# One kernel, another order: the opening steps of a fused attention and expert layer re-sequenced on five engines

## What was changed

The same steps stand in another order in the lists of the five engines for the first two rows. No step is added, taken out or altered. The helper functions and the loop are as they were.

```diff
--- before.py
+++ after.py
@@ -347,46 +347,46 @@
                 sp.wait_ge(ko_mm, u - 1)
                 load_c(u // 2, u % 2)
 
+            stage_in(0)
+            sp.dma_start(sign[:, :], sign_c).then_inc(const_in, 16)
             load_whole(0, 0, 2)
-            sp.dma_start(sign[:, :], sign_c).then_inc(const_in, 16)
             sp.dma_start(plain[:, :, :], plain_c.rearrange("p (n l) -> p n l", l=L)).then_inc(const_in, 16)
-            stage_in(0)
             stage_in(1)
             stage_in(2)
+            load_whole(1, 2, 6)
             stage_in(3)
-            load_whole(1, 2, 6)
+            load_c(0, 1)
             stage_in(4)
-            load_c(0, 1)
+            reload_c(2)
             stage_in(5)
             stage_in(6)
+            sp.dma_start(res[:, 0, :], row_of(x, 0)).then_inc(res_in[0], 16)
             stage_in(7)
             stage_in(8)
+            load_x(1)
             stage_in(9)
-            load_x(1)
-            sp.dma_start(res[:, 0, :], row_of(x, 0)).then_inc(res_in[0], 16)
             stage_in(10)
-            reload_c(2)
             stage_in(11)
             stage_in(12)
             stage_in(13)
             stage_in(14)
+            stage_in(15)
             reload_c(3)
-            stage_in(15)
             stage_in(16)
             stage_in(17)
             stage_in(18)
             stage_in(19)
             stage_in(20)
+            stage_in(21)
             load_x(2)
-            stage_in(21)
             stage_in(22)
+            stage_in(23)
             reload_c(4)
-            stage_in(23)
+            reload_c(5)
             stage_in(24)
             stage_in(25)
             stage_in(26)
             stage_in(27)
-            reload_c(5)
             stage_in(28)
             sp.wait_ge(job_mm, RES_STAGED)
 
@@ -566,50 +566,50 @@
             turn_staged(1)
             turn_staged(2)
             query(0)
-            turn_staged(3)
             pe.wait_ge(whole_in[1], 16)
             odd_key(0)
+            turn_staged(3)
+            even_key(1)
             turn_staged(4)
             first_corr(0)
             query(1)
             turn_staged(5)
             turn_staged(6)
-            even_key(1)
             odd_key(1)
             turn_weights(0)
             turn_staged(7)
+            transform_weights(0)
             turn_staged(8)
-            transform_weights(0)
+            first_corr(1)
             turn_staged(9)
+            even_key(2)
             turn_staged(10)
-            first_corr(1)
-            even_key(2)
             turn_staged(11)
             query(2)
             attended(0, 11)
+            odd_key(2)
             turn_staged(12, 1)
+            turn_staged(13)
             turn_weights(1)
-            turn_staged(13)
             turn_staged(14, 1)
+            turn_staged(15)
+            transform_weights(1)
+            turn_staged(16, 1)
+            turn_staged(17)
             first_corr(2)
-            turn_staged(15)
+            turn_staged(18, 1)
+            query(3)
             even_key(3)
-            turn_staged(16, 1)
-            transform_weights(1)
-            turn_staged(17)
-            query(3)
-            odd_key(2)
+            attended(1, 18)
             turn_weights(2)
-            attended(1, 18)
-            turn_staged(18, 1)
+            odd_key(3)
             turn_staged(19, 2)
-            transform_weights(2)
             turn_staged(20, 1)
-            odd_key(3)
             turn_staged(21, 2)
             turn_staged(22, 1)
+            transform_weights(2)
+            turn_staged(23, 2)
             first_corr(3)
-            turn_staged(23, 2)
             turn_staged(24, 1)
             pe.wait_ge(split_ready, 1)
             split_key(4)
@@ -788,65 +788,65 @@
                 xs = xa[:, u % 2 * CH:(u % 2 + 1) * CH]
                 norm(xs, xs, 0).then_inc(q_out, 1)
 
+            stage_hi(0)
             normalize(0)
-            stage_hi(0)
+            normalize(1)
             key_real(0)
             stage_hi(1)
             key_imaginary(0)
+            query_swapped(0)
             stage_hi(2)
-            query_swapped(0)
             stage_hi(3)
-            normalize(1)
+            key_real(1)
             stage_hi(4)
             odd_key_out(0)
+            exponentials(0)
+            key_imaginary(1)
             stage_hi(5)
-            exponentials(0)
             query_swapped(1)
+            weights_hi(0)
             stage_hi(6)
-            key_real(1)
-            weights_hi(0)
-            key_imaginary(1)
             stage_hi(7)
+            weights_swapped(0)
             stage_hi(8)
-            weights_swapped(0)
             stage_hi(9)
             stage_hi(10)
             normalize(2)
             key_real(2)
+            query_swapped(2)
             exponentials(1)
-            query_swapped(2)
+            odd_key_out(1)
             stage_hi(11)
             key_imaginary(2)
-            normalize(3)
             stage_hi(12)
             stage_hi(13)
+            weights_hi(1)
+            normalize(3)
             stage_hi(14)
-            odd_key_out(1)
             stage_hi(15)
-            weights_hi(1)
+            weights_swapped(1)
+            stage_hi(16)
+            stage_hi(17)
+            odd_key_out(2)
             exponentials(2)
-            stage_hi(16)
-            weights_swapped(1)
-            stage_hi(17)
+            stage_hi(18)
             key_real(3)
+            query_swapped(3)
             key_imaginary(3)
-            query_swapped(3)
             weights_hi(2)
-            odd_key_out(2)
-            stage_hi(18)
             stage_hi(19)
-            weights_swapped(2)
             stage_hi(20)
-            split_c_hi(4, 0, 2)
+            split_q_hi(4, 0, 2)
             stage_hi(21)
             stage_hi(22)
-            odd_key_out(3)
+            weights_swapped(2)
             stage_hi(23)
             stage_hi(24)
+            split_c_hi(4, 0, 2)
+            odd_key_out(3)
+            exponentials(3)
+            stage_hi(25)
             product_hi(2)
-            stage_hi(25)
-            split_q_hi(4, 0, 2)
-            exponentials(3)
             stage_hi(26)
             act.wait_ge(wo_mm, 3)
             act.wait_ge(split_ready, 1)
@@ -1006,21 +1006,21 @@
             scale_and_shift(0, 0, mv1, rstd1, ln1)
             query_terms(0)
             query_terms(1)
+            weight_terms(0)
             next_scale_and_shift(1)
-            weight_terms(0)
             sums(0)
+            constants_lo()
             query_terms(2)
-            constants_lo()
             weight_terms(1)
             sums(1)
+            next_scale_and_shift(2)
             query_terms(3)
+            split_q_lo(4, 0)
             weight_terms(2)
             split_c_lo(4, 0)
-            next_scale_and_shift(2)
             sums(2)
             scale_and_shift(1, 0, mv2, rstd2, ln2)
             product_lo(2)
-            split_q_lo(4, 0)
             def body(m, k, att, back, ffn, more):
                 i = 2 * m + k
                 j = i - 2
@@ -1196,52 +1196,52 @@
             statistics(xa, 0, 0, ln1_step, mv1)
             stage_lo(0)
             stage_lo(1)
+            constants_hi()
+            query_real(0)
             stage_lo(2)
-            query_real(0)
+            query_sum(0)
             stage_lo(3)
-            query_sum(0)
             stage_lo(4)
-            constants_hi()
             dve.wait_ge(zeroed, 1)
             choose(0)
             stage_lo(5)
+            query_real(1)
             stage_lo(6)
-            query_real(1)
+            query_sum(1)
+            stage_lo(7)
             next_statistics(1)
-            stage_lo(7)
-            query_sum(1)
             stage_lo(8)
+            stage_lo(9)
             even_real(0)
             odd_real(0)
-            stage_lo(9)
             stage_lo(10)
             choose(1)
             residual(0)
+            stage_lo(11)
             query_real(2)
-            stage_lo(11)
             stage_lo(12)
-            query_sum(2)
             stage_lo(13)
             stage_lo(14)
-            choose(2)
+            query_sum(2)
             stage_lo(15)
-            stage_lo(16)
             even_real(1)
             odd_real(1)
+            stage_lo(16)
             stage_lo(17)
+            choose(2)
+            stage_lo(18)
             residual(1)
+            next_statistics(2)
+            stage_lo(19)
+            stage_lo(20)
+            dve.wait_ge(x2, 2)
+            statistics(res[:, 0, :], 1, 0, ln2_step, mv2)
             query_real(3)
-            stage_lo(18)
+            stage_lo(21)
             query_sum(3)
-            stage_lo(19)
+            stage_lo(22)
             even_real(2)
             odd_real(2)
-            stage_lo(20)
-            next_statistics(2)
-            stage_lo(21)
-            stage_lo(22)
-            dve.wait_ge(x2, 2)
-            statistics(res[:, 0, :], 1, 0, ln2_step, mv2)
```

## The computation

```python
x = x + autocorrelation(layernorm(x), ctx, ctx)      # x, ctx: (32, 128, 1024); 8 heads
x = x + ffn(layernorm(x), A, B, Wr)

# autocorrelation(Q, K, V), along the 128 steps of a row:
corr = ifft(fft(q) * conj(fft(k))).real
w, idx = top_k(corr, 9); w = softmax(w)
out = sum_i w_i * v[min(idx_i + pos, 127)]

# ffn(x, A, B, Wr):
scores = x @ Wr.T                                   # 64 experts
gates = softmax(top_k(scores, 16)), 0 elsewhere
out = einsum('nkr,kdr->nd', einsum('nd,krd->nkr', x, A) * gates, B) * 2.0
```

## The kernel as it stood

| | before |
|---|---|
| time, median of 3 | 1269.11 us |
| the profiled execution | 1271.59 us, span 1269.8 us |
| TensorE busy over the span | 1232.4 us (97%) |
| VectorE busy over the span | 979.9 us (77%) |
| ScalarE busy over the span | 980.7 us (77%) |
| GpSimd busy over the span | 790.9 us (62%) |
| TensorE busy, 0 to 80 us | 52.60 us (the sum of eight windows of 10 us) |

### One profiled run, no edit

How to read it: one execution, slowest core, us unless ns; L and a number is a source line. 1 busy time by engine, 2 the same in 40 slices (tenths; PEclk the granted TensorE clock), 3 DMA queues, 4 the chain that set the end, 5 groups by cost and what they waited for, 6 DMA issues and landing times.

```text
span 1269.8 us, 24457 instructions
## 1 busy us (share of the span) xinstructions
PE 1232.4 (97%) x6546; PEld 1034.8 (81%) x6546; DVE 979.9 (77%) x3391; ACT 980.7 (77%) x1846; POOL 790.9 (62%) x763
## 2 busy tenths in 40 slices
PE   6689999999999999999999999999999999999998
PEld 3367888888888888888888888888888888888876
DVE  6788787877887787888787788778788878777741
ACT  7878777888877878877888887787887787888720
POOL 2465676676676667667667667667766766766620
PEclk9989999999999999999999999999999999999999
DMA  6322111111101111111112110111111111111010
GB/s 215 125 92 68 56 38 67 66 66 41 66 25 66 66 66 50 57 46 45 66 66 66 41 66 25 66 66 66 45 62 44 47 66 66 66 42 59 1 41 26
DMA packets 31599, 76.67 MB, mean 60 GB/s; under 512 B 4304, under 2 KB 7632, under 8 KB 31568
## 3 DMA queue, kind: packets, MB, share of 16 engines
q1 hardware_dynamic: 31568, 76.30, 17.6%
HBM read 59.51 MB, written 16.78 MB: 60 GB/s over the span
## 4 chain that ended last, share of the span: by engine, by line
PE 91%; ACT 3%; DVE 3%; issue 1%; DMA 0%; POOL 0%; SPq 0%; DVEq 0%; ACTq 0%; POOLq 0%
PE bank L423 27%; PE bank L425 26%; PE bank L424 26%; PE bank L433 4%; PE bank L479 4%; PE bank L633 2%; ACT wo_s L701 1%; PE bank L560 0%; DVE bt_lo L1148 0%; DMA y<-a_rows 0%; ACT we_s L701 0%; DVE rest L1087 0%; ACT qs L701 0%; ACT bt_hi L701 0%; DVE rest L1095 0%
## 5 line engine op out<-in xcount | busy, mean ns | idle before, releaser
L423 PE MATMUL bank<-aw_hi,t_hi 128*128 128x288 f32 (+1 forms) x768 | 252.6, 329 | 1.1 <-DVE t_lo L1272 1.1
L425 PE MATMUL bank<-aw_hi,t_lo 128*128 128x288 f32 (+1 forms) x768 | 252.7, 329 | 0.0
L424 PE MATMUL bank<-aw_lo,t_hi 128*128 128x288 f32 (+1 forms) x768 | 252.5, 329 | 0.0
L1037 POOL TENSOR_TENSOR qs<-qs,ke_i 128x512 f32<-128x512 f32 x60 | 77.7, 1295 | 240.2 <-ACT ke_i L890 240.2
L423 PE MATMUL bank<-bt_hi,t_hi 128*128 128x512 f32 x512 | 203.1, 397 | 1.4 <-DVE t_lo L1272 1.1
L424 PE MATMUL bank<-bt_lo,t_hi 128*128 128x512 f32 x512 | 203.1, 397 | 0.0
L425 PE MATMUL bank<-bt_hi,t_lo 128*128 128x512 f32 x512 | 203.0, 397 | 0.0
L423 PEld LDWEIGHTS bank<-aw_hi,t_hi 128*128 128x128 f32 x768 | 144.7, 188 | 14.2 <-issue 1.3
L424 PEld LDWEIGHTS bank<-aw_lo,t_hi 128*128 128x128 f32 x768 | 144.8, 189 | 13.0
L425 PEld LDWEIGHTS bank<-aw_hi,t_lo 128*128 128x128 f32 x768 | 144.9, 189 | 11.5
L701 ACT ACTIVATE ke_r<-bank 64x512 f32<-64x512 f32 x128 | 75.6, 591 | 58.8 <-PE bank L425 58.0
(11 more groups left out here) (146 smaller groups left out, 3421.7 us busy)
## 6 DMA issues: line engine op xcount, KB each, us to landing
xa<-x SPq DMA_DIRECT2D x32, 512.0 KB, 3.4
c<-ctx SPq DMA_DIRECT2D x64, 256.0 KB, 3.4
res<-x SPq DMA_DIRECT2D x32, 512.0 KB, 3.9
out<-y SPq DMA_DIRECT2D x32, 512.0 KB, 2.9
y<-a_rows SPq DMA_DIRECT2D x8, 256.0 KB, 2.9
res<-a_rows SPq DMA_DIRECT2D x8, 256.0 KB, 4.2
y<-b_rows SPq DMA_DIRECT2D x6, 256.0 KB, 2.8
y<-b_t SPq DMA_DIRECT2D x6, 256.0 KB, 3.8
```

Source lines behind the costliest of these rows:

```text
L423: nc.tensor.matmul(dst, st[0], mv_[0], start=start, stop=False)
L424: nc.tensor.matmul(dst, st[0], mv_[1], start=False, stop=False)
L425: return nc.tensor.matmul(dst, st[1], mv_[0], start=False, stop=stop)
L1037: tt(qs[:, :], qs[:, :], ke_i[:, s, :], ALU.mult).then_inc(q_terms, 1)
```

## Measured

Run time stayed within half a per cent, down by 0.18%.

| | before | after |
|---|---|---|
| time, median of 20 runs | 1269.30 us (1267.64 to 1272.66) | 1268.03 us (1265.89 to 1270.48) |
| ratio of the times | | 0.9982, 95% interval 0.9975 to 0.9990 |
| the profiled execution | 1271.59 us, span 1269.8 us | 1269.89 us, span 1268.1 us |
| TensorE busy, 0 to 80 us | 52.60 us | 54.33 us (the sum of eight windows) |
| start of choices 1, 2, 3, 4 | 16.81, 31.36, 43.02, 68.06 us | 17.48, 34.35, 51.09, 68.02 us |

What follows compares the result with a forecast made beforehand. TensorE bounds the steady part, but in the first two rows it idles behind VectorE and ScalarE. An opening about 2.5 us shorter gave 1269.1 - 2.5 = 1266.6 us; predicted 1266.7 us, range 1264.0 to 1269.8.

Steps and rivals of the forecast that it cites:

- Each microsecond by which TensorE starts its dense work sooner goes through to the end: Opening, first two rows: only idle time before about 75 us can be won, and an earlier dense start shortens the whole equally.
- VectorE and ScalarE are busy 8 to 9 us of each ten from 30 to 80 us: Opening: these two engines carry 8 to 9 us of each ten, while TensorE is busy 5.7 to 8.2.
- the wait of 3.92 us: VectorE at 52 to 56 us in the old order: this idle of 3.9 us goes when the second weights are swapped sooner.
- The walk through the choices of delays: VectorE's opening, followed with old durations: first choice 0.4 us sooner, second unmoved, third 4.7 later, fourth 3.3 sooner.
- a risk for the other side: Stage tile ahead of constants delays first key 1 us, ScalarE's late swaps gate the fourth choice: 1272 us; chance of slower 0.12.
- about 71: ScalarE's norm of row 0 in the new order comes at about 71 us, against 72.08 in the old order.
- The 2.9 us: TensorE's first expert transposes, at 75.16 us in the old order, start some 2.9 us sooner.
- The swap of the query gains 2.4 us: ScalarE's opening: the swap of the query that stood at 77.73 us comes some 2.4 us sooner.
- the tighter engine: Opening: once the fourth choice starts at about 64.7 us, ScalarE limits more tightly, with its norm of row 0 at about 71.

## Looking back

### Why the forecast of about 2.4 us less came out on the right side, and which of its steps failed

**The measured outcome.** The forecast was 1266.7 us with a range of 1264.0 to 1269.8 us; measured were 1268.03 us after and 1269.30 before (20 runs each, ratio 0.9982 [0.9975, 0.9990]). The main cause of the gain is that TensorE starts the dense work of the loop about half a microsecond sooner: with TensorE's waits filled by matmuls whose result nobody reads, so that its clock stayed at 1.00 in every window looked at, the old order took 1268.16 us and the new 1267.63. The rest goes with the clock that TensorE was granted (full 2.4 GHz, half 1.2 GHz). On one chip the mean granted clock was 0.9947 with the new order against 0.9939, and of the mean difference of 1.23 us a fit puts 0.69 us (standard error 0.21) on the order and 0.54 us on the clock. The order's part is clear of noise; that the new order as such meets less time at half clock is not shown, since the clocks differ by 0.0008 with a standard error of 0.0007. The gain is smaller than forecast because most of what was counted on is time that the old order lost to the clock and the new one loses too, and because the constants arrive later in the new one.

**"Each microsecond by which TensorE starts its dense work sooner goes through to the end": right.** With the waits filled in both orders, ScalarE's first copies for the loop were 0.49 us ahead, the first store of a row 0.48 us and the whole 0.53 us. The reading beside it, that VectorE and ScalarE are busy 8 to 9 us of each ten from 30 to 80 us, is wrong in one place: VectorE was busy 5.11 us between 50 and 60 us, where it had the wait of 3.92 us that the forecast itself names. That wait was gone in the new order, as forecast.

**The walk through the choices of delays: right as a walk, but it left out the late constants, and that step failed.** VectorE picks the strongest delays (a "choice", about 6 us) once for each of the four units. The forecast followed the new order by hand and had the second choice unmoved, the third 4.7 us later and the fourth at 64.7 instead of 68.1 us, with ScalarE's copy of the second weights at about 41 us and their swap at about 43.5. In the profiled execution the three choices started at 34.35, 51.09 and 68.02 us, the copy at 44.28 and the swap at 46.78. With only the first loads and one ScalarE copy put back in their old order the choices started at 31.51, 47.87 and 64.81 us, the copy at 41.01, the swap at 43.56 and the first expert transposes at 72.23 (forecast 72.3): the walk met all of these when the constants were not late. That the constants arrive later (first key at 7.29 instead of 6.08 us) stood in the forecast as a risk for the other side, and had no term in its sum; the sum even had the first choice 0.4 us sooner, and it came 0.67 us later (and did not move with the loads put back, 16.80 against 16.81). With the loads put back the whole took 1267.59 us against 1270.73 for the kernel before on that chip, ratio 0.9969 [0.9959, 0.9980], so 3.1 us less by the medians. The cost of the late constants is between 0.24 us (first store at 116.04 against 116.28 us in the filled new order) and about 1.4 us (from fits on two chips at equal clock, 2.12 against 0.69 us); the runs don't fix it closer.

**The larger step that failed: comparing a walk at full clock with a trace that had lost time to the clock.** The walk used durations of unhindered work and was set against 68.06 us (fourth choice), 72.08 (ScalarE's norm of row 0) and 75.16 (TensorE's first expert transposes) of the old order, where TensorE's clock was 0.83 in the windows from 60 to 80 us. The old order with its waits filled has those three at 66.88, 70.89 and 73.50. So 1.2 to 1.7 us of the "gain" were time that the old order itself recovers at full clock. Against the right baseline the fourth choice gains 1.33 us, the norm of row 0 nothing (70.85 against 70.89; the forecast's "about 71" for the new order was met, and its 1.1 us of gain were not there), and the transposes 0.70 us, where 2.9 had been forecast. The 2.9 us can be followed through four traces: 1.66 us from the old order to the old order filled (75.16 to 73.50), 0.70 from there to the new order filled (72.80), and 0.57 to the new order with its first loads put back (72.23). Only the middle part is what the change brings with the clock out of the way. The new order loses time to the clock as well: unfilled, its transposes started at 75.65 us in one execution and 74.40 in another, against 72.80 filled.

**"The swap of the query gains 2.4 us": mis-sized by the same step.** ScalarE's swap of the query, among its last copies ahead of the loop, gains 0.50 us at full clock (74.80 against 75.30; the old order unfilled had it at 77.73). ScalarE had been named as the tighter engine, rightly: from the norm on it runs without a gap in the new order, and only its idle of 0.48 us was there to be won.

**A term that was missing: the clock.** The forecast had no term for the clock, in either order. That the clock can move the time by more than the change does is shown: in the old order, filling only the 3.75 us wait before the last query product raised the mean clock from 0.9939 to 0.9969 and took 1.7 us off the mean time (1270.20 to 1268.52). That the new order gains by it is not, as said above. The Trainium skill, in "TensorE: Matmul & The Clock Gate", "Part 1: The HAM clock gate", says that the watch on activity behind the clock gate runs freely and does not restart with a kernel; by that rule the loss can differ between executions of one program, and the traces agree: two executions of the kernel before had 0.96 and 0.77 from 40 to 60 us.

**The last row.** In the profiled pair 1.54 of 1.7 us lie after the store near 1236 us (33.16 against 31.62 us), with a clock of 0.78 against 1.00 at 1251 to 1255 us. A second trace of each kernel shows the same: 33.1 us and a clock of 0.87 before, 31.6 us and 1.00 after. But the old order with one wait of the opening filled, whose last row is that of the kernel before, had 31.6 us and 1.00 too, so the stretch does not belong to the old order as such. Whether the shifted start of the row makes it rarer or this was chance is open; so few traces can't tell.

### What to carry to other kernels

Before comparing a hand-made schedule with a trace, walk the old order in the same way: time that the trace lost to a lowered clock is otherwise booked as a gain of the change. A cost that is named as a risk, as the later constants were here, needs a term in the sum as well. Where an order changes the length of TensorE's waits ahead of dense work, ask for the granted clock of every execution and fit the time by it; a cheap test is to fill the waits in both versions with matmuls whose result nobody reads. A single pair of traces can show a difference of this size in a stretch that the change never touched, as here in the last row.

### What the runs showed of the hardware that was not expected

The last step of the fourth choice, a VectorE product with both inputs in SBUF, took 0.69 us in all four traces of kernels in the old order and 1.29 to 1.50 us in the four in the new (1.31 us with the waits filled). GpSimd was idle beside it in the old order. In the new one, filled, its timeline has a subtraction running from 70.43 to 71.70 us, and VectorE's product, started at 70.94, ended at 72.25:

```profile
70.43 1.27 POOL L1016 TENSOR_TENSOR ze_lo<-we,ze_hi 128x512 fp32r<-128x512 f32 x1
71.66 1.74 POOL L1018 TENSOR_TENSOR zo_lo<-wo,zo_hi 128x512 fp32r<-128x512 f32 x1
```

The product's last 0.55 us fit behind the first subtraction's end, and the second subtraction, with VectorE's next work beside it, took 1.74 instead of 1.27 us. The Trainium skill, in "SBUF — State Buffer", section "SBUF: two separate sides", says that of a VectorE instruction with two SBUF inputs and a GpSimd instruction that reads SBUF the one that starts first shuts the other out for its whole length; the trace agrees for the product (0.62 us lost). So do the other three traces in the new order, where the product starts between 0.33 and 0.53 us behind the subtraction and ends 0.55 to 0.56 us behind its end. It is no matter of the new order alone: in the second trace of the kernel before the third choice had a GpSimd product beside its last step, which took 1.79 us there and 0.69 in the first trace. It was not tried with the subtraction moved away. In the filled new order the longer product cost nearly half of the 1.33 us that the new order had won at that point.

How strongly the time spreads with the clock was the other surprise: 23 executions of one unchanged kernel on one chip reached from 1267.74 to 1273.07 us, those at a clock of 0.996 at 1268.64 us in the mean and those at 0.992 at 1271.77.
